# Paired heads in eight attention steps instead of seven

## What was changed

The number of paired steps goes from 7 to 8, which is all attention steps. Step 7 is now paired: its operands are loaded in halves of 64 rows, its scores and maxima are one matmul per tile. Its scores in iteration 7 and its maxima (from slot 8 of iteration 6 on) change form with it; the iteration of paired scores beside full-height maxima is iteration 7 and not 6. The constant rows for steps 7 and 8 that aren't paired are now loaded for steps 8 and 9.

```diff
-PAIRED = 2 * B - 1
+PAIRED = 2 * B
```

## The computation

```python
# attention: 16 heads, DK = DV = 8
w = jnp.einsum('bshd,bzhd->bhsz', q, k) / jnp.sqrt(jnp.float32(DV))
vw = jnp.einsum('bhsz,bzhd->bshd', jax.nn.softmax(w, axis=-1), v)
x = x + (vw.reshape(b, s, NHEADS * DV) @ Wo.T + bo)
# cell: six nodes, 8 heads of 16
for c in range(NUM_NOD):
    q = ew[c, 0] * (nodes[in_q] @ We[eq] + be[eq])      # k, v likewise
    nodes[c] = act_w[c] * _mha(q, k, v, Wq[c], Wk[c], Wv[c], Wo[c]) + q
x = x + _layernorm(nodes[NUM_NOD - 1], ln_g, ln_b)
```

## Baseline

| | us |
|---|---|
| median of 3 runs | 3167.01 |
| lowest, highest | 3163.59, 3168.01 |
| the profiled execution | 3161.86 |
| its span | 3160.1 |
| TensorE busy in the span | 3025.7 (96%) |
| VectorE busy | 2571.8 (81%) |
| ScalarE busy | 2378.9 (75%) |
| TensorE's share of the chain that ended last | 86% |

### Profiler output for the unedited kernel

One profiled execution on the slowest core, in us unless ns is written; L12 is line 12 of the kernel. 1 busy time (PEld: TensorE's weight loads), 2 busy tenths in 40 slices (PEclk: granted clock), 3 DMA queues, 4 the chain that ended last, 5 costly groups with the idle time before them and its releaser, 6 DMA issues.

```text
span 3160.1 us, 86642 instructions
## 1 busy us (share of the span) xinstructions
PE 3025.7 (96%) x37369; PEld 1241.8 (39%) x37369; DVE 2571.8 (81%) x2488; ACT 2378.9 (75%) x4611; POOL 803.0 (25%) x688
## 2 busy tenths in 40 slices
PE   4799999999999999999999999999999999999997
PEld 3122222223444444444444444444444444444432
DVE  7789888888887888888888888888878888878882
ACT  0088888887777777777777777877777877777776
POOL 1212232313223122222112222112222112222212
PEclk7599999999999999999999999999999999999999
DMA  5412332354443553443453453554453544444401
GB/s 158 126 54 66 87 91 72 87 114 94 98 84 95 105 106 88 91 99 95 98 107 85 89 102 89 104 107 88 92 97 91 102 107 91 101 84 101 73 24 36
DMA packets 165466, 290.50 MB, mean 92 GB/s; under 512 B 36319, under 2 KB 66675, under 8 KB 164934
## 3 DMA queue, kind: packets, MB, share of 16 engines
q1 hardware_dynamic: 165084, 284.97, 40.7%
HBM read 192.62 MB, written 92.24 MB: 90 GB/s over the span
## 4 chain that ended last, share of the span: by engine, by line
PE 86%; ACT 4%; DVE 4%; issue 2%; SPq 2%; DMA 1%; POOL 1%; ACTq 0%; POOLq 0%; DVEq 0%
PE acc L912 27%; PE sc L880 26%; PE ring L892 22%; PE sc L851 5%; ACT probs L1046 4%; DVE mx L1403 3%; PE sc L848 2%; PE ring L861 2%; POOL xhat L1156 0%; DMA xt<-rest_t 0%; ACT ctx_t L1087 0%; PE ring L871 0%; SPq L514 0%; PE sc L833 0%; DMA res_sb<-resid 0%
## 5 line engine op out<-in xcount | busy, mean ns | idle before, releaser
L1403 DVE TENSOR_REDUCE mx<-ring 128x1 f32<-128x1024 f32 x2048 | 2428.5, 1220 | 482.0 <-PE ring L892 472.3
L1046 ACT ACTIVATE probs<-sc 128x512 f32<-128x512 f32 x4096 | 2150.5, 602 | 546.3 <-PE sc L880 541.7
L892 PE MATMUL ring<-k_aug,q_aug 96*32 96x512 bf16 (+1 forms) x13696 | 1587.5, 382 | 27.8 <-DVE mx L1403 18.4
L880 PE MATMUL sc<-q_aug,k_aug 99*32 99x512 bf16 (+1 forms) x13696 | 1555.0, 381 | 36.4 <-ACT probs L1046 22.2
L912 PE MATMUL acc<-probs,v_sb 128*32 128x512 f32 x8192 | 1079.6, 595 | 5.0 <-ACT ctx_t L1087 3.5
L880 PEld LDWEIGHTS sc<-q_aug,k_aug 99*32 99x32 bf16 (+1 forms) x13696 | 435.2, 95 | 895.9 <-ACT probs L1046 508.8
L892 PEld LDWEIGHTS ring<-k_aug,q_aug 96*32 96x32 bf16 (+1 forms) x13696 | 435.6, 96 | 555.7 <-DVE mx L1403 280.5
L455 POOL CAST msp<-mx 128x32 bf16<-128x32 f32 x64 | 13.5, 211 | 1300.5 <-DVE mx L1403 1300.5
L912 PEld LDWEIGHTS acc<-probs,v_sb 128*32 128x32 f32 x8192 | 246.6, 110 | 220.4 <-issue 75.3
L455 POOL CAST ksp<-k 128x1024 bf16<-128x1024 f32 x31 | 32.2, 1038 | 817.3 <-ACT k L1064 789.0
L1128 POOL TENSOR_TENSOR ctx_t<-ctx_t,rden_b 128x2048 f32<-128x2048 f32 x31 | 141.3, 4558 | 48.3 <-DMA rden_b<-rdens 48.3
(11 more groups left out here) (133 smaller groups left out, 921.8 us busy)
## 6 DMA issues: line engine op xcount, KB each, us to landing
k_aug<-parts_k SPq DMA_DIRECT2D x300, 128.0 KB
q_aug<-parts_q SPq DMA_DIRECT2D x300, 128.0 KB
parts_k<-ksp SPq DMA_DIRECT2D x32, 768.0 KB, 4.5
parts_q<-qsp SPq DMA_DIRECT2D x32, 768.0 KB, 3.6
xv<-xt SPq DMA_DIRECT2D x32, 512.0 KB, 5.4
res_sb<-resid SPq DMA_DIRECT2D x32, 512.0 KB, 6.7
xk<-xt SPq DMA_DIRECT2D x31, 512.0 KB, 3.6
xq<-xt SPq DMA_DIRECT2D x31, 512.0 KB, 4.4
```

The lines of the kernel that those rows point to most:

```text
L880: last = pe.matmul(bank[m, :], k_aug[rows, g % 2, h, 128 * kc + m.start:128 * kc + m.stop], q_aug[rows, g % 2, h, 512 * qh:512 * qh + 512] ...
L892: last = pe.matmul(region[m, half, :], q_aug[rows, par, h, 128 * qb + m.start:128 * qb + m.stop], k_aug[rows, par, h, 512 * half:512 * hal ...
L1046: act.activation(probs[:, n % PRING, score_head(g, n, j), :], bank, ACT.Exp).then_inc(s["exp_done"], 1)
L1403: dve.tensor_reduce(mx[:, at // 16, at % 16 // 2, h:h + 1], region, AX.XY, ALU.max).then_inc(free, 1)
```

## On the chip

The edit hardly moved the run time (-0.21%).

The changed kernel takes 3157.45 us in the median of 20 runs (3150.12 to 3164.43), the kernel before 3165.46 us in 20 runs (3156.44 to 3168.01). The ratio is 0.9979 with a 95% interval of 0.9971 to 0.9986: 4.4 to 9.2 us gained, 6.6 us at its middle (the two medians lie 8.0 us apart). A second set of runs gave 3156.66 against 3162.72 us, ratio 0.9979 (0.9970 to 0.9989).

The account below looks back on a forecast made before the run. The prediction took TensorE to bound the stretch where the change acts. A full iteration of 94.60 us traded for a paired one of 88.10 us gave 6.5 us gained and a forecast of 3160.5 us, range 3156.0 to 3164.5.

Parts of the forecast that it names:

- A full iteration is traded for a paired one, and the mixed one only moves: Attention iterations: paired, mixed, full becomes paired, paired, mixed, a net trade of one full iteration for one paired.
- The sum of 6.5 us: Iterations that change form: the full one lost took 94.60 us, the paired one inserted 88.10 us, so 6.5 us gained.
- The paired iteration put in: The inserted even iteration, with the tail's two transposes, was priced like the existing paired one of 88.10 us.
- the extra projection of the first node step: In the inserted paired iteration: claimed to be already inside the 87.40 us, so nothing was added for it.
- The small work: Projections, transposes and output: claimed to hide in the paired iteration's idle 5 to 7 us, not the full one's 1.4 us.
- The mixed iteration, estimated at up to 1 us less without the tail: Paired scores beside full-height maxima, 101.40 us before; moved to an odd iteration without tail transposes, up to 1 us less.
- TensorE bounds the stretch: Between two scalings of the contexts: TensorE busy 93.18 of 94.60 us full, 82.35 of 87.40 paired, 100.79 of 101.40 mixed.
- A paired slot, of the 32 in an iteration, takes 2.45 us, a full one 2.60: Check by spacing of context products: 32 slots at 0.15 us are 4.8 us, the rest of the gain small work.
- The strongest way to the other side: late operands for the first node step: First node step, now first at full height: operands land late behind a shorter iteration, ending at about 3170 us.
- Its price of some 10 us: TensorE's single wait if the first node step's operands land late: some 10 us.

## Afterwards

### Why the prediction was right

The kernel became faster because step 7's scores and maxima run paired (one matmul of half the rows per tile, with its neighbour in the other half): one full iteration was traded for one paired one, and the mixed one, of paired scores beside full-height maxima, came one later. From the second to the eighth scaling of the contexts (GpSimd does one per iteration), the stretch that holds it, the two traces of the old form took 549.10 and 548.44 us, and the four of the new form 542.29 to 543.18: 5.3 to 6.8 us apart, 6.0 in the mean, beside 6.6 us (4.4 to 9.2) in the timed runs. Point by point:

- *A full iteration is traded for a paired one, and the mixed one only moves.* Right. With six paired steps and not seven the kernel took 3170.31 us against 3163.08, 0.23% longer (0.14 to 0.32%), and the mixed iteration stood one earlier.
- *The sum of 6.5 us, a full iteration of 94.60 less a paired one of 88.10.* Right in size: mixed and full took 196.00 us, paired and mixed take 190.47, which is 5.5. One term was too good. The paired iteration put in was taken as 88.10 us, that of another even one, and it took 90.32 (90.5 to 90.7 in three further traces). The step that failed is that the extra projection of the first node step "is already inside the 87.40 us, so I add nothing for it": the 87.40 us are those of an odd iteration, which has the projection and not the tail's transposes; the 88.10 us have the transposes and not the projection; the new iteration has both. By the lists of matmuls the new stretch has the same 125 score tiles and 16 transposes as the one of 88.15 us in the same trace, and beside half a slot of context products the projection's 2.0 us more. The small work did not hide in the paired iteration's idle time either: TensorE's busy time rose by 2.6 us and its idle time stayed (6.7 and 6.3 us). The mixed iteration, estimated at up to 1 us less without the tail (which the sum left out), took 100.15 us instead of 101.40. The border between two stretches hangs on a transfer and moves by some tiles: the 88.10 us hold 125 of an iteration's 128 score tiles and the 94.60 us 126, so both terms were somewhat low; mixed and full together hold 256 tiles in either kernel, and their sum is firmer than each alone. That 6.5 us and the 6.6 us of the timed runs agree so closely is luck: errors of 1 to 2 us cancelled, and the runs' interval is nearly 5 us wide.
- *TensorE bounds the stretch.* True of the mixed and the full iteration (busy 99.99 of 100.15 us and 93.18 of 94.60), half true of the paired one. There the work taken from TensorE, 10 us over the two iterations, came out as 5.5 us, and TensorE's idle time rose by 4.5 us. By the profile's waits VectorE's two maxima of a slot (2.33 us) and ScalarE's exponentials (603 ns each, four in a slot) pace it: they end 2.4 and 1.9 us of the 6.3 us of idle time. No run made either of them faster, so that is read and not tried.
- *A paired slot, of the 32 in an iteration, takes 2.45 us, a full one 2.60.* Right, and it is the overlap of matmuls in opposite halves of the rows that makes it so, not the smaller number of instructions. With every maximum put in the same half as the score beside it, at the same number of instructions, score and maximum start 0.22 us apart and not 0.01, a paired iteration takes 97 to 101 us, more than a full one, and the kernel 3250.2 us. The Trainium skill, "TensorE: Matmul & The Clock Gate", section "Part 3: Packing small matmuls — row/col tiling", says that tiles in distinct row groups run at once; these starts agree.
- *The strongest way to the other side: late operands for the first node step.* They weren't late: no wait of TensorE for a transfer shows in iterations 6 and 7. Its price of some 10 us was thus not tried. A late load does show two iterations on, behind the store of the last attention result: 4.8 and 2.7 us of wait in two traces of the changed kernel, 1.2 us in the one of before, but also 2.5 us with six paired steps. With that wait taken out, by loads that don't follow the store, the changed kernel took 3153.64 us against 3156.66. So the changed kernel loses some 3 us there; the kernel before gained 0.07% by the same removal, which can't be told from none (0.16% to -0.02%). That the change makes the loads later is not shown: the last of them was issued 6.5 to 6.7 us ahead of need in the kernel before, in both traces of the changed kernel and with six paired steps, and what differs is how long it took to land (7.7, then 11.4 and 9.1, then 9.1 us). One number stays open: with the wait removed from both, the kernels were 10.1 us apart in timed runs (3161.69 and 3151.55), and their traces show 6.1 us from the second to the eighth scaling.

The predicted time of 3160.5 us was 3 us too high. Half of that is the starting point, 3167.0 us in the median of three runs, where 20 runs gave 3165.5; the other half is that the medians of 20 runs lie 8.0 us apart and not 6.5, while their ratio puts the gain at 6.6.

### What to carry to other kernels

Where the two forms of a loop body alternate, count whole iterations that change form and take each price from the trace of an iteration with the same chores; a price from an iteration that lacks one of them is too low (here by 2.2 us). Count the tiles in a stretch too: one that ends a few tiles early looks cheaper than an iteration is. A form that unburdens the busiest engine is worth only what the next engines leave: here 5.5 of 10 us. In this kernel, matmuls of half the rows gained only where their neighbours in issue order use the other half: a slot of 2.45 us, against 2.67 in the same half and 2.60 at full height.

### What the runs showed of the hardware

In the changed kernel TensorE waited 4.8 us for a load. The granted clock read 0.81 in the 10 us that hold the wait and 0.85 in the next 10, which is a part of the time at 1.2 GHz and not 2.4 (in steps of 3 us from 976 us on it read 0.53, 0.50, 0.83 and 1.00), and the projection behind the wait took 3.78 us and not 1.98. In a second trace of the same kernel, with a wait of 2.7 us, the two read 0.90 and 0.93; after 2.5 us with six paired steps and 1.2 us in the kernel before they stayed at 1.00. A late load can thus cost more than its wait.

The same load of 512 KB, the last of the same seven, landed after 7.7 us in the kernel before, 11.4 and 9.1 us in two traces of the changed kernel, 9.1 us with six paired steps, and 6.9 us where each maximum uses the same half of the rows as the score beside it.

In that last kernel the clock stayed at 0.50 from 160 to 200 us, with TensorE busy 39.8 of the 40 us by the records, where the changed kernel read 0.82 from 160 to 180 us and 1.00 after that:

```profile
160.00:180.00 20.00, 19.81 (x55) 4.23 (x56) 9.06 (x8) 9.77 (x18) 5.41 (x4) 0.50 0.00 1
180.00:200.00 20.00, 20.00 (x60) 3.93 (x52) 8.49 (x8) 8.13 (x15) 0.96 (x2) 0.50 0.11 40
200.00:220.00 20.00, 20.00 (x108) 6.31 (x104) 11.52 (x10) 12.73 (x26) 7.14 (x8) 0.74 0.12 43
```

That is one run, and why it rose late was not followed up.
